# Graph attention kernel: ten of sixteen tiles picked, a full-height mask product, two crossing buffers, edge weights copied on ScalarE

## The edit

Ten tiles of a group are picked and six are gathered. The buffers of the masks and 0/1 matrices move and grow accordingly. The mask product takes all 128 rows (the rows from 25 on hold values that match no block, in `only` -BIG). There are two crossing buffers: the first crossing of a group uses `ohx[0]`, all further ones `ohx[1]`. The 16 copies of transposed edge weights from PSUM go from VectorE to ScalarE, between its first two and its other loads of index rows.

```diff
@@ -50,7 +50,7 @@
 GW = 2 * DIM
 EW = HEADS + 1
 COUNT_STEPS, PLACE_STEPS = 8, 17
-PICKED = 8
+PICKED = 10
 FETCHED = CHUNKS - PICKED
 PIECES = PICKED // 2
 BLOCKS = -(-NT // 2)
@@ -130,7 +130,7 @@
         nm = [sb(f"nm{k}", [P, 1]) for k in range(2)]
         es_n = sb("es_n", [P, 2 * SPREAD])
         es3 = sb("es3", [P, 2 * 3 * SPREAD], BF16)
-        only = sb("only", [32, SPREAD], BF16)
+        only = sb("only", [P, SPREAD], BF16)
         node_f = sb("node_f", [P, NT + 1])
         tile_row = sb("tile_row", [1, ROWS + 2], I32)
         ed_n = sb("ed_n", [P, NT * HEADS])
@@ -201,13 +201,13 @@
 
         drow, ohd = ([cells(ex_buf, (2 * q + k) * GROUP // 2, GROUP, dt) for k in range(2)]
                      for q, dt in ((0, I16), (1, BF16)))
-        ohx = cells(ex_buf, 2 * GROUP, GROUP, BF16)
-        vrow = [cells(ex_buf, 5 * GROUP // 2 + k * PICKED * P // 2, PICKED * P, BF16) for k in range(2)]
-        rrow = [cells(scan, CHUNK // 2 + k * PICKED * P // 2, PICKED * P, BF16)[0:BLOCKS, :] for k in range(2)]
-        ohr = [cells(scan, CHUNK // 2 + (2 + k) * PICKED * P // 2, PICKED * P, BF16)[0:BLOCKS, :] for k in range(2)]
+        vrow = [cells(ex_buf, 2 * GROUP + k * PICKED * P // 2, PICKED * P, BF16) for k in range(2)]
+        rrow = [cells(scan, CHUNK // 2 + k * PICKED * P // 2, PICKED * P, BF16) for k in range(2)]
+        ohr = [cells(scan, CHUNK // 2 + (2 + k) * PICKED * P // 2, PICKED * P, BF16) for k in range(2)]
         past = 2 * CHUNK - 2 * WORK * GW - 4 * DIM
         ohv = [[cells(g_ring, past + (2 * q + k) * PICKED * P // 2, PICKED * P, BF16) for q in range(2)]
                for k in range(2)]
+        ohx = [cells(ex_buf, 2 * GROUP + PICKED * P, GROUP, BF16), cells(g_ring, past + 2 * PICKED * P, GROUP, BF16)]
         ed_e = edf[:, 0:CHUNK]
         es_all = edf[:, CHUNK:2 * CHUNK]
         fwd = edf[:, CHUNK:2 * CHUNK]
@@ -326,6 +326,13 @@
 
             lo, hi = (eng.value_load(tile_row[0:1, bass.ds(2 * i + q, 1)], min_val=0, max_val=NT - 1) for q in (0, 2))
             return eng.snap(lo), eng.snap(hi)
+
+        def first_extra(eng, lo, hi, body):
+
+            second = nc.s_assert_within(lo + 1, 1, NT - 1, skip_runtime_bounds_check_because="lo < hi")
+            with eng.If(lo < hi):
+                body(second)
+                eng.nop()
 
         def groups(eng, body, peeled):
 
@@ -591,14 +598,15 @@
                                base=1 - P, pattern=[[0, 64]], channel_multiplier=1).then_inc(k_id, 1)
             pool.wait_ge(k_id, 4)
             pool.memset(dist_c[96:ROWS, REST * HEADS:], 0.0).then_inc(late_pad, 1)
-            only_f = md[0][0:BLOCKS, 0:SPREAD]
+            only_f = md[0][:, 0:SPREAD]
+            pool.wait_ge(late_pad, 1)
             pool.memset(only_f, 0.0).then_inc(late_pad, 1)
             pool.wait_ge(late_pad, 2)
             pool.affine_select(out=only_f.rearrange("p (h r) -> p h r", h=HEADS),
                                in_=only_f.rearrange("p (h r) -> p h r", h=HEADS), compare_op=ALU.is_equal, fill=-BIG,
                                base=0, pattern=[[0, HEADS], [-1, BLOCKS]], channel_multiplier=1).then_inc(late_pad, 1)
             pool.wait_ge(late_pad, 3)
-            pool.tensor_copy(only[0:BLOCKS, :], only_f).then_inc(late_pad, 1)
+            pool.tensor_copy(only[:, :], only_f).then_inc(late_pad, 1)
             pool.wait_ge(late_pad, 4)
 
 
@@ -709,11 +717,23 @@
                 act.dma_start(vrow[k], low_rows[bass.ds(i, 1), 0:PICKED * P]
                               .to_broadcast([P, PICKED * P])).then_inc(row_in[k], 16)
                 act.dma_start(rrow[k], block_rows[bass.ds(i, 1), 0:PICKED * P]
-                              .to_broadcast([BLOCKS, PICKED * P])).then_inc(row_in[k], 16)
+                              .to_broadcast([P, PICKED * P])).then_inc(row_in[k], 16)
 
             act.wait_ge(r_out, 112)
             act.wait_ge(e_tr, 4)
-            groups(act, rows, 2)
+            rows(0, 0)
+            rows(1, 1)
+            n = 4
+            for b in range(8):
+                for q in range(2):
+                    act.wait_ge(e_tr, n + 1)
+                    o = coef[:, 0:TILES * HEADS].rearrange("p (a b h) -> p b h a", b=8, h=HEADS)[:, b, 4 * q:4 * q + 4, :]
+                    act.copy(o, ps[4 + n % 2][:, 0:4 * ROWS].rearrange("p (h a) -> p h a", h=4)).then_inc(e_ev, 1)
+                    n += 1
+            with act.Fori(1, TPC // 2) as j:
+                rows(2 * j, 0)
+                rows(2 * j + 1, 1)
+            rows(TPC - 1, 0)
 
 
             e_by_group = ex3[:, :, 0:HEADS].rearrange("p (c j) h -> p j c h", j=TPC)
@@ -1007,7 +1027,7 @@
                 for t in range(2):
                     o = ps[n][:, t * SPREAD:(t + 1) * SPREAD]
                     edges = slice((2 * n + t) * P, (2 * n + t + 1) * P)
-                    mm(o, ohr[k][:, edges], only[0:BLOCKS, :], start=True, stop=False, skip_group_check=True)
+                    mm(o, ohr[k][:, edges], only[:, :], start=True, stop=False, skip_group_check=True)
                     for q in range(2):
                         for m in range(3):
                             last = mm(o, ohv[k][q][:, edges], es3[:, (3 * q + m) * SPREAD:(3 * q + m + 1) * SPREAD],
@@ -1021,10 +1041,15 @@
                     pe.wait_ge(v_e, (PIECES + 1) * (i - 2) + 1)
                 own_terms(i, k, ohd[k], lo, True).then_inc(p_d, 1)
 
-                def extra(d):
+                def extra(d, q):
                     pe.wait_ge(q_x, d)
-                    own_terms(i, k, ohx, d, False).then_inc(p_x, 1)
-                rest_of(pe, lo, hi, extra)
+                    own_terms(i, k, ohx[q], d, False).then_inc(p_x, 1)
+                first_extra(pe, lo, hi, lambda d: extra(d, 0))
+                with pe.If(lo + 1 < hi):
+                    with pe.Fori(lo + 2, hi + 1) as d:
+                        extra(d, 1)
+                    pe.nop()
+                pe.nop()
                 pe.wait_ge(q_e, i + 1)
                 for n in range(PIECES):
                     pick(i, k, n)
@@ -1369,15 +1394,6 @@
             head_sums(NT - 1, 0, NT // 2)
 
 
-            n = 4
-            for b in range(8):
-                for q in range(2):
-                    dve.wait_ge(e_tr, n + 1)
-                    o = coef[:, 0:TILES * HEADS].rearrange("p (a b h) -> p b h a", b=8, h=HEADS)[:, b, 4 * q:4 * q + 4, :]
-                    copy(o, ps[4 + n % 2][:, 0:4 * ROWS].rearrange("p (h a) -> p h a", h=4)).then_inc(e_ev, 1)
-                    n += 1
-
-
             dve.wait_ge(b_mm, 1)
             ts(below, ps[6][0:64, 0:PAIRS], thr_f[0:64, :], None, ALU.is_lt, ALU.add,
                accum_out=cnt[:, :]).then_inc(b_cnt, 1)
@@ -1455,13 +1471,23 @@
                 dve.wait_ge(row_in[k], 24 * (i - k) + 48)
                 ts(ohd[k], drow[k], node_f[:, bass.ds(lo, 1)], None, ALU.is_equal).then_inc(q_d, 1)
 
-                def extra(d):
-                    dve.wait_ge(p_x, d)
-                    ts(ohx, drow[k], node_f[:, bass.ds(d, 1)], None, ALU.is_equal).then_inc(q_x, 1)
-                rest_of(dve, lo, hi, extra)
+                def extra(d, q, done):
+                    dve.wait_ge(p_x, done)
+                    ts(ohx[q], drow[k], node_f[:, bass.ds(d, 1)], None, ALU.is_equal).then_inc(q_x, 1)
+
+                first_extra(dve, lo, hi, lambda d: extra(d, 0, d))
+                third = nc.s_assert_within(lo + 2, 2, NT - 1, skip_runtime_bounds_check_because="lo + 1 < hi")
+                with dve.If(lo + 1 < hi):
+                    extra(third, 1, lo + 1)
+                    dve.nop()
+                with dve.If(lo + 2 < hi):
+                    with dve.Fori(lo + 3, hi + 1) as d:
+                        extra(d, 1, d)
+                    dve.nop()
+                dve.nop()
                 for q in range(2):
                     ts(ohv[k][q], vrow[k], node_f[:, q:q + 1], None, ALU.is_equal)
-                ts(ohr[k], rrow[k], node_f[0:BLOCKS, 0:1], None, ALU.is_equal).then_inc(q_e, 1)
+                ts(ohr[k], rrow[k], node_f[:, 0:1], None, ALU.is_equal).then_inc(q_e, 1)
 
             def collect(i, k):
```

## The computation

```python
h = jax.nn.leaky_relu(feat @ W.T + b, negative_slope=0.2).reshape(N, 8, 64)
e_src = jnp.sum(h * w_att_src, axis=-1)
e_dst = jnp.sum(h * w_att_dst, axis=-1)
e = jax.nn.leaky_relu(e_src[src] + e_dst[dst], negative_slope=0.2)
m = jax.ops.segment_max(e, dst, num_segments=N)
ex = jnp.exp(e - m[dst])
s = jax.ops.segment_sum(ex, dst, num_segments=N)
a = ex / s[dst] * dist
msg = h[src] * a[:, :, None]
out = jax.ops.segment_sum(msg, dst, num_segments=N)
...
# second layer
neigh_mean = jax.ops.segment_sum(x[edge_src], edge_dst, num_segments=n) / deg[:, None]
h = x @ W_self + neigh_mean @ W_neigh + bias
# layer norm of h, * gamma + beta
```

## Where the time went without the edit

| | before |
|---|---|
| median of 3 runs | 3166.85 us (3163.45 to 3179.49) |
| profiled execution | 3173.55 us, span 3171.7 us |
| busy: PE / PEld | 2610.4 us (82%) / 1502.6 us (47%) |
| busy: DVE | 2189.8 us (69%) |
| busy: ACT | 1527.9 us (48%) |
| busy: POOL | 2150.8 us (68%) |
| DMA | 570.24 MB, mean 180 GB/s |

### Its profile

One profiled execution on the slowest core, in us unless ns is written; L12 is line 12 of the kernel. 1 busy time (PEld: TensorE's weight loads), 2 busy tenths in 40 slices (PEclk: granted clock), 3 DMA queues, 4 the chain that ended last, 5 costly groups with the idle time before them and its releaser, 6 DMA issues.

```text
span 3171.7 us, 72484 instructions
## 1 busy us (share of the span) xinstructions
PE 2610.4 (82%) x11566; PEld 1502.6 (47%) x11567; DVE 2189.8 (69%) x4797; ACT 1527.9 (48%) x4133; POOL 2150.8 (68%) x2074
## 2 busy tenths in 40 slices
PE   6887999884189999999999997677777888888887
PEld 3334676552045555555555554344444444444554
DVE  7786765545765666666666676667777887777776
ACT  2330000001155555555566665666677776666664
POOL 3556777777277777777777764777777776656551
PEclk9997998876599999999999999657899999999999
DMA  4553443320177777777777775777777777766663
GB/s 113 142 144 91 124 122 101 80 70 7 27 221 206 206 220 214 224 230 228 231 244 237 232 230 182 204 204 204 215 222 230 229 232 212 222 190 208 202 192 99
DMA packets 237137, 570.24 MB, mean 180 GB/s; under 512 B 69163, under 2 KB 69164, under 8 KB 236970
## 3 DMA queue, kind: packets, MB, share of 16 engines
q0 software_dynamic: 137984, 412.77, 45.7%
q10 hardware_dynamic: 65538, 132.16, 12.8%
q1 hardware_dynamic: 33576, 24.88, 2.8%
HBM read 515.71 MB, written 52.54 MB: 179 GB/s over the span
## 4 chain that ended last, share of the span: by engine, by line
PE 36%; issue 18%; POOL 13%; DMA 11%; DVE 11%; DVEq 4%; ACT 3%; ACTq 2%; SPq 0%; POOLq 0%
PE banks L1065 11%; POOL es_r L639 10%; PE banks L1101 9%; DMA g_ring<-h_tab,idx_ring 8%; PE banks L1136 5%; PE banks L1145 5%; POOL g_ring L658 4%; PE banks L964 2%; DVE st L1210 1%; DMA xt<-x 1%; PE banks L1067 1%; DVE coef L1685 1%; DMA es_r<-es_tab,st_i 1%; DVE ohr_rest L1451 1%; DVEq L320 1%
## 5 line engine op out<-in xcount | busy, mean ns | idle before, releaser
L658 POOL DMA_INDIRECT g_ring<-h_tab,idx_ring x1568 | 1614.0, 1029 | 692.6 <-issue 416.1
L1065 PE MATMUL banks<-msg,oh_rest 128*128 x1560 | 855.4, 637 | 69.8 <-DVE oh_rest L1451 55.3
L753 ACT ACTIVATE msg<-g_ring,coef (+1 forms) x1572 | 418.2, 336 | 284.8 <-SPq L569 169.7
L1101 PE MATMUL banks<-ex_buf,ohr_rest 128*128 x780 | 410.7, 526 | 165.6 <-DVE ohr_rest L1451 164.9
L830 ACT ACTIVATE ex_buf<-g_ring (+1 forms) x393 | 415.3, 1057 | 170.6 <-SPq L575 131.0
L639 POOL DMA_INDIRECT es_r<-es_tab,st_i x392 | 407.9, 1041 | 129.2 <-issue 125.6
L1067 PEld LDWEIGHTS banks<-ex_buf,oh_rest 128*128 128x128 f32 x1560 | 296.5, 190 | 373.2 <-issue 373.2
L1605 DVE TENSOR_TENSOR msg<-g_ring,coef (+1 forms) x393 | 377.5, 961 | 138.3 <-SPq L569 89.5
L1451 DVE TENSOR_SCALAR oh_rest<-iod,dst_e 128x128 f32<-128x128 f32 x780 | 235.9, 311 | 213.4 <-PE banks L1067 180.8
L1683 DVE TENSOR_TENSOR coef<-g_ring,ex_buf (+1 forms) x393 | 272.4, 693 | 122.4 <-ACT banks L833 93.1
L1101 PE MATMUL banks<-coef,ohr_rest 128*128 x780 | 338.2, 434 | 0.0
(11 more groups left out here) (196 smaller groups left out, 3122.8 us busy)
## 6 DMA issues: line engine op xcount, KB each, us to landing
ex_buf<-node_tab ACTq DMA_DIRECT2D x49, 512.0 KB
g_ring<-h_tab,idx_ring POOLq DMA_INDIRECT x1568
xt<-x ACTq DMA_DIRECT2D x94, 256.0 KB, 3.6
h_tab<-ho SPq DMA_DIRECT2D x49, 256.0 KB, 3.0
ex_buf<-low_rows ACTq DMA_DIRECT2D x49, 256.0 KB
x_tab<-hn ACTq DMA_DIRECT2D x49, 256.0 KB, 3.9
h_tab<-ho ACTq DMA_DIRECT2D x49, 256.0 KB
ho<-h_tab ACTq DMA_DIRECT2D x49, 256.0 KB, 4.4
```

The lines of the kernel that those rows point to most:

```text
L658: pool.indirect_dma_start(g_ring[:, k * GW + t * DIM:k * GW + (t + 1) * DIM], None, table, bass.IndirectOffsetOnAxis(ap=idx_ring[:, 2 * m ...
L753: last = act.activation(msg[:, bass.ds((u % WEIGHED) * GW + col, HEAD_DIM)], g_ring[:, bass.ds((u % RING) * GW + col, HEAD_DIM)], ACT.Copy ...
L1065: mm(ps[k][:, :], one_hot[:, :], msg[:, bass.ds((u % WEIGHED) * GW + t * DIM, DIM)], start=start, stop=True, skip_group_check=True)
L1101: last = mm(ps[k][:, :], one_hot[:, :], part[:, bass.ds((u % SPLIT) * GW + t * DIM, DIM)], start=start and part is hi_r, stop=True, skip_g ...
```

## On the chip

The edit saved 3.2% of the run time.

| | before | after |
|---|---|---|
| median | 3173.17 us (3163.45 to 3180.16, 4 runs) | 3069.2 us (3060.84 to 3077.9, 4 runs) |
| ratio to before | | 0.9675, 95% interval 0.963 to 0.9719 |
| profiled execution / span | 3173.55 / 3171.7 us | 3073.95 / 3072.1 us |
| gathers of source terms | 392 | 294 |
| the long serial scans start at | 814.14 us | 706.56 us |

The account below looks back on a forecast made before the run. GpSimd's gathers were taken to end the edge-term stage before, TensorE after: TensorE done at 685, plus 36 us of VectorE, scans near 721 instead of 814, 93 us earlier; 3166.85 - 93 = 3074 us, range 3052 to 3115.

Parts of the forecast that it names:

- Gathers fewer by two per group: GpSimd in the edge-term stage: 98 fewer gathers of 1.37 us save 134 us, last piece ready near 678 instead of 811.6.
- A full-height mask product takes a tile from 0.81 to 0.62 us: TensorE's picked tiles: seven equal products take 0.62 us, so ten tiles take 6.2 us where eight took 6.5.
- The second crossing buffer takes waits away: TensorE and VectorE at crossings: waits such as VectorE's 8.58 us behind TensorE, which hold back the sums, go.
- 7.8 us per group from 294, and an allowance: TensorE's end of the stage: 7.2 us plus 0.6 coupling, over 49 groups 382 us, to 676; 685 with slips.
- VectorE's own work on its 13 blocks of edges: VectorE after TensorE's end: 13 pieces at some 2.7 us each, about 36 us, hidden before; scans start near 721.
- The copies on ScalarE free little: Start of TensorE's edge terms: moving copies to ScalarE gains little, so the start stays at about 294 us.
- The strongest way to the other side: Edge-term stage: full height saves nothing, VectorE bound over 10.5 us per group, TensorE ends near 810; about 3200 us; slower 0.02.

## Review

### Why the prediction was right

It said 3074 us (3052 to 3115); measured were 3069.2. The main cause of the 104 us is a swap of what ends the stage of the edge terms. Before, GpSimd's 392 gathers at 1.37 us ended it, with 35 us of VectorE waiting for a gathered piece; the change takes 98 of them away and gives the work to TensorE, which could carry it only because the same change made its picked tiles cheaper and took its waits away. The numbers: the serial scans start at 706.56 us instead of 814.14, 107.6 us earlier. With ten tiles picked, but the mask product at 25 rows and one crossing buffer, the kernel took 3217.3 us, slower than the 3171.94 of before, although GpSimd was relieved as much. With the cheap tiles and both buffers but eight tiles picked it took 3173.04, as before. Neither half gives anything alone.

- **Gathers fewer by two per group, 98 x 1.37 = 134 us, so the last gathered piece (one block of edges for VectorE) is ready near 678 us.** Right: 133.6 us of GpSimd's time went, at the same 1.37 us for each. The last gather starts at 675.5 us; before, the last piece was taken up 4.9 us behind the start of the last gather (811.6 - 806.7), so it is ready by an estimated 680. Only 107.6 us reached the scans, since GpSimd no longer ends the stage: VectorE comes to that piece at 703.9.
- **A full-height mask product takes a tile from 0.81 to 0.62 us.** Right: 0.60 us. With 25 rows put back it was 0.81 again and the kernel took 3145.01 us, 76 more. In the timeline a 25-row product lasts 0.25 us, as long as the 128-row one; what it costs is the change of height on either side of it: it starts 0.62 us behind the start of the six products before it instead of 0.51, with 0.16 us of idle before its weight load, and the products behind it start 0.19 us behind its start instead of 0.09. The Trainium skill, "TensorEngine Tiling (Array Packing)", Key Properties, says that changing the tiling mode drains the TensorE; no row here names a tiling mode, and the trace agrees in so far as both the load of the 25 rows and the products behind it start later than between equal heights.
- **The second crossing buffer takes waits away.** Right, but the sum had no term of its own for it: with one buffer the kernel took 3131.82 us, 63 more, and its last sum of picks came 55 us later. Part of that is clock. With one buffer, behind a stall of 1.14 and one of 1.93 us, tiles ran at 1.17 us instead of 0.60, at a granted clock of 0.51, the lower of the two levels (1.2 instead of 2.4 GHz); such tiles cost 26 us in all. In the kernel before, the granted clock was 0.86 from 480 to 600 us and 0.76 from 600 to 737; there stalls of these two kinds took 30.3 us, and tiles slower than 0.81 us (most at 1.39) cost 37 us more. With two buffers the clock was 1.00 from 480 us on, with the full height and with 25 rows alike. The Trainium skill, "TensorE: Matmul & The Clock Gate", What's actually happening, says that the gate follows how busy TensorE has been; the trace agrees, with the slow tiles right behind the stalls and 1.00 where TensorE was 94% busy. The busy share of a long stretch does not settle the clock by itself: it was 0.76 at 84% busy before, and 0.82 at 79% with one buffer. The prediction took every tile at the full clock and did not say why the slow ones would go; that this held is a step for which it gave no argument.
- **7.8 us per group from 294, and an allowance: the last sum at 685.** It came at 671.2, from 295.0: 7.7 us per group, and the 9 us of allowance were not used. This is the one term that was off by more than a few us; it put the scans at 721, 14 us too late, and so the gain at the scans at 93 us where 107.6 came. That 3074 lies only 5 us from the result is in part luck: the 93 were taken from 3166.85, the median of three runs, and from the 3173.17 of the four runs they would give 3080.
- **VectorE's own work on its 13 blocks of edges, about 36 us, comes out from under the gathers.** Right: 35.4 us from the last sum to the scans, with no wait for a gathered piece.
- **The copies on ScalarE free little.** From GpSimd's last product of the stage before to the first own terms it was 28.1 us (269.18 to 297.31) and is 23.3 us (271.72 to 295.01): an estimated 4.8 us. They were not put back alone, so this is read from two traces and not shown by a run.
- **The strongest way to the other side, about 3200 us: the full height saves nothing, VectorE is bound by over 10.5 us of work per group, and its 36 us come behind.** It did not come. A kernel near it exists: without full height and second buffer it took 3217.3 us, with the last sum at 814 and VectorE's 35 us behind it, 10.6 us per group. But there TensorE's own tiles of 0.81 us and more and its waits set the pace, and not VectorE's work, which was 297.69 us busy out of 525.

What the stage lost, the kernel lost, but for 8 us in the profiled executions (107.6 of the stage, 99.6 of the span; the medians differ by 104). The part from the start of the scans to the end, which the change does not touch, took 2357.6 us before and 2365.5 after, and 2354.5, 2372.7, 2365.6 and 2364.3 in the four variants (25 rows; one buffer; eight tiles; 25 rows and one buffer). It scatters by 18 us among kernels that share its code, so the 8 us are within that scatter; no run shows a cause for them.

### What to carry to other kernels

When two engines share a stage, moving work from the one that ends it pays only up to the other's end, and the work that was hidden behind the first (here 35.4 us of VectorE) must be added: write down both ends, and the tail of each, before moving anything. Look at the repeat time of the receiving engine's inner step and not at the durations of its instructions; a short product between tall ones cost 0.21 us per tile, though its own duration was no longer. And look for a second buffer where the producer's wait blocks other duties of its own, here the sums that the consumer was waiting for.

### What the runs showed of the hardware

The two costs nearly add up: the last sum of picks came 79 us later with only the 25-row mask product put back and 55 us later with only the single crossing buffer put back, 134 us in sum, and 143 us later with both (814.0 - 671.2). Short stalls of TensorE cost clock as well as time: with one buffer, 34.3 us of stalls at 12 groups (about 3 us each) were followed by slow tiles that cost 26 us more. The change of height cost about the same at either level of the clock: a tile took 0.81 us with the 25-row product and 0.60 without at the full clock, 1.39 and 1.17 at the lower one, so 0.21 and 0.22 us. And 1152 KB of index rows per group (512 + 320 + 320) instead of 818 KB, at a DMA share of 0.56 to 0.58 instead of 0.27 to 0.46, left the gathers' pace at 1.37 us.
